# Two feed-forward stages: normalised rows in two buffers, the second pair's rows made in the middle of the first pair's up-projection

### What is the reference?

```python
ln_out = layernorm(x, ln3_s, ln3_b)           # over the 256 channels
mlp_out = gelu(ln_out @ w1 + b1) @ w2 + b2    # 256 -> 1024 -> 256
return x + mlp_out
```

### What does the change do?

The normalised rows (`hT`, its high and its low part) get a second buffer, chosen by the parity of the pair. TensorE's first up-projection is cut into two halves of four tiles, and the transposes of pair 1 stand between them. ScalarE makes the rows of pair 1 between the gelu of the first four and of the last four tiles of pair 0. In the loop the order stays the same; only the buffer alternates. No product, activation or transfer is added or dropped.

```diff
-        hT, (hT_hi, hT_lo) = sb.split(f"m{stage}_hT", [P, KC, PT])
+        hT, (hT_hi, hT_lo) = sb.split(f"m{stage}_hT", [P, 2, KC, PT])
...
-            def rows_lo(p):
+            def rows_lo(p, par):
                 gp.wait_ge(hT_hi_ok, p + 1)
-                gp.tensor_tensor(hT_lo[:, :, :], hT, hT_hi[:, :, :], ALU.subtract).then_inc(hT_ok, 1)
+                gp.tensor_tensor(hT_lo[:, par, :, :], hT[:, par, :, :], hT_hi[:, par, :, :], ALU.subtract).then_inc(hT_ok, 1)
...
-            rows_lo(0)
+            rows_lo(0, 0)
             gp.wait_ge(w_hi_ok, 3)
             gp.tensor_tensor(w2_lo[:, :, :], w2, w2_hi[:, :, :], ALU.subtract).then_inc(w2_ok, 1)
-            rows_lo(1)
+            rows_lo(1, 1)
             hidden_lo(0, 0)
...
-            def up(p):
+            def up(p, par, blocks=range(NF)):
                 pe.wait_ge(hT_ok, p + 1)
-                for f in range(NF):
+                for f in blocks:
...
             ln_transpose(0)
-            up(0)
+            up(0, 0, range(NF // 2))
             ln_transpose(1)
+            up(0, 0, range(NF // 2, NF))
             over_steps(pe, body)
...
-            layer_norm(0)
+            layer_norm(0, 0)
             core.wait_loaded(act, stage, "w2")
             act.activation(w2_hi[:, :, :], w2, ACT.Copy).then_inc(w_hi_ok, 1)
-            activate(0, 0)
-            layer_norm(1)
+            activate(0, 0, range(NF // 2))
+            layer_norm(1, 1)
+            activate(0, 0, range(NF // 2, NF))
             hidden_hi(0, 0)
```

More of the change, by code:

```diff
@@ L1394, in body @@
                 if within(p, 2):
-                    rows_lo(p + 2)
+                    rows_lo(p + 2, par)
                 if within(p, 1):
                     hidden_lo(p + 1, 1 - par)
-            rows_lo(0)
+            rows_lo(0, 0)
             gp.wait_ge(w_hi_ok, 3)
             gp.tensor_tensor(w2_lo[:, :, :], w2, w2_hi[:, :, :], ALU.subtract).then_inc(w2_ok, 1)
-            rows_lo(1)
+            rows_lo(1, 1)
             hidden_lo(0, 0)
@@ L1425, in up @@
                         mm = split_product(pe, at, [w[:, k, f * P:(f + 1) * P] for w in (w1_hi, w1_lo)],
-                                           [h[:, k, :] for h in (hT_hi, hT_lo)], k == 0, k == KC - 1)
+                                           [h[:, par, k, :] for h in (hT_hi, hT_lo)], k == 0, k == KC - 1)
                     if f % 2:
@@ L1440, in body @@
                 if within(p, 1):
-                    up(p + 1)
+                    up(p + 1, 1 - par)
                 if within(p, 2):
@@ L1454, in _, with layer_norm @@
         def _(act):
-            def layer_norm(p):
+            def layer_norm(p, par):
                 act.wait_ge(lt_ok, p + 1)
                 for k in range(KC):
-                    done = act.activation(hT[:, k, :], bank[6][:, k * PT:(k + 1) * PT], ACT.Identity,
+                    done = act.activation(hT[:, par, k, :], bank[6][:, k * PT:(k + 1) * PT], ACT.Identity,
                                           scale=core.col(ln_s, k), bias=core.col(ln_b, k))
@@ L1461, in layer_norm, with activate @@
                 act.wait_ge(hT_raw, p + 1)
-                act.activation(hT_hi[:, :, :], hT, ACT.Copy).then_inc(hT_hi_ok, 1)
-            def activate(p, par):
-                for f in range(NF):
+                act.activation(hT_hi[:, par, :, :], hT[:, par, :, :], ACT.Copy).then_inc(hT_hi_ok, 1)
+            def activate(p, par, blocks=range(NF)):
+                for f in blocks:
                     if f % 2 == 0:
@@ L1480, in body @@
                 if within(p, 2):
-                    layer_norm(p + 2)
+                    layer_norm(p + 2, par)
                 if within(p, 1):
```

### What does the profiler show before the change?

One profiled execution on the slowest core, in us unless ns is written; L12 is line 12 of the kernel. 1 busy time (PEld: TensorE's weight loads), 2 busy tenths in 40 slices (PEclk: granted clock), 3 DMA queues, 4 the chain that ended last, 5 costly groups with the idle time before them and its releaser, 6 DMA issues. The chain is left out here.

```text
span 2133.1 us, 40585 instructions
## 1 busy us (share of the span) xinstructions
PE 1937.6 (91%) x15496; PEld 1698.7 (80%) x15496; DVE 1279.9 (60%) x2546; ACT 1076.3 (50%) x2920; POOL 511.7 (24%) x346
## 2 busy tenths in 40 slices
PE   6999996998999999999899999999988986899874
PEld 4677774997999999999689999999988984566653
DVE  6888886235555555555555555555552364888873
ACT  3787877544444334443453344434346543566653
POOL 3555453543200000000240000000005514223220
PEclk9999999999999999999999999999998997899986
DMA  5000001300000000002200000000030000000000
GB/s 189 2 2 2 2 2 42 118 1 6 6 6 5 0 5 5 5 5 89 75 6 1 6 5 5 5 0 5 28 91 1 1 1 1 1 11 6 10 7 10
DMA packets 29533, 40.72 MB, mean 19 GB/s; under 512 B 1922, under 2 KB 21476, under 8 KB 29156
## 3 DMA queue, kind: packets, MB, share of 16 engines
q1 hardware_dynamic: 29412, 39.06, 5.5%
HBM read 32.76 MB, written 2.10 MB: 16 GB/s over the span
## 5 line engine op out<-in xcount | busy, mean ns | idle before, releaser
L762 DVE TENSOR_TENSOR w_head_lo<-banks,w_head_hi 128x512 fp32r<-128x512 f32 x128 | 88.0, 691 | 252.5 <-ACT w_head_hi L674 244.9
L693 ACT ACTIVATE arena<-banks 128x512 f32<-128x512 f32 x128 | 69.5, 593 | 298.1 <-PE banks L551 298.1
L470 POOL TENSOR_TENSOR w_hT_lo<-arena,w_hT_hi 128x512 fp32r<-128x512 f32 x16 | 20.6, 1290 | 813.1 <-ACT w_hT_hi L648 813.1
L686 ACT ACTIVATE arena<-banks,arena 128x129 f32<-128x129 f32 x512 | 180.6, 374 | 40.1 <-DVE arena L742 40.0
L960 POOL TENSOR_TENSOR arena<-arena 128x1024 f32<-128x1024 f32 x64 | 150.7, 2378 | 161.9 <-DVE arena L1246 161.9
L674 ACT ACTIVATE w_head_hi<-banks 128x512 fp32r<-128x512 f32 x128 | 76.1, 597 | 191.6 <-PE banks L561 191.6
L1164 ACT ACTIVATE arena<-arena 128x128 f32<-128x128 f32 x512 | 162.6, 394 | 1.8 <-DVE arena L1255 1.7
L116 PE MATMUL banks<-w_kv_lo,w_hi 128*128 128x256 f32 x512 | 147.1, 287 | 9.9 <-DVE arena L728 9.9
L116 PE MATMUL banks<-w_wo_lo,w_head_hi 128*128 128x256 f32 x512 | 148.6, 290 | 1.3 <-DVE w_head_lo L762 1.3
L118 PE MATMUL banks<-w_kv_hi,w_hi 128*128 128x256 f32 x512 | 147.0, 287 | 0.0
L117 PE MATMUL banks<-w_kv_hi,w_lo 128*128 128x256 f32 x512 | 146.9, 287 | 0.0
(11 more groups left out here) (299 smaller groups left out, 5696.4 us busy)
## 6 DMA issues: line engine op xcount, KB each, us to landing
arena<-in_L_xattn_wq SPq DMA_DIRECT2D x8, 512.0 KB, 4.8
arena<-in_L_xattn_wk SPq DMA_DIRECT2D x8, 512.0 KB, 5.8
arena<-in_L_xattn_wv SPq DMA_DIRECT2D x8, 512.0 KB, 6.6
arena<-in_L_xattn_wo SPq DMA_DIRECT2D x8, 512.0 KB, 9.4
arena<-ctx_t SPq DMA_DIRECT2D x16, 256.0 KB, 2.5
x<-in_x SPq DMA_DIRECT2D x4, 512.0 KB, 6.5
ctx_t<-in_ctx_t SPq DMA_DIRECT2D x1, 2048.0 KB, 11.7
arena<-in_L_xattn_w SPq DMA_DIRECT2D x2, 1024.0 KB, 12.8
```

Of the source, the lines that this page charges most:

```text
L686: done = act.activation(prob[:, b, i, :], score_tile(c, j), ACT.Exp, scale=SCALE, bias=shift[:, b, i:i + 1], accum_out=total[:, b, i:i + 1])
L693: act.activation(probT[:, b, :, :], bank[5 + b][:, :].rearrange("p (h q) -> p h q", h=HG), ACT.Copy).then_inc(probT_ok, 1)
L762: dve.tensor_tensor(head_lo[:, two, :], bank[5 + half][:, :].rearrange("p (h t) -> p h t", h=2), head_hi[:, two, :], ALU.subtract).then_in ...
```

### What were the times without the change?

| | |
|---|---|
| time, median of 3 (lowest to highest) | 2133.93 us (2133.77 to 2134.12) |
| time of the profiled execution | 2134.8 us |
| its span | 2133.1 us |
| TensorE (PE) busy | 1937.6 us, 91% |
| VectorE (DVE) busy | 1279.9 us, 60% |
| ScalarE (ACT) busy | 1076.3 us, 50% |
| GpSimd (POOL) busy | 511.7 us, 24% |
| mean granted clock of TensorE | 0.957 of full speed |

### Faster or slower?

The kernel needs nearly the same time, 0.42% less.

The changed kernel takes 2123.74 us (median of 5 runs, 2123.26 to 2126.92) against 2133.93 us before (median of 5 runs, 2132.68 to 2134.51): 10.2 us less. The ratio worked out from all these runs is 0.9958 (9.0 us) with a 95% interval of 0.9945 to 0.997, so the change is worth between 6.4 and 11.7 us. The profiled execution took 2125.11 us, its span is 2123.4 us, and the mean granted clock is 0.960 (before 0.957).

What follows compares the result with a forecast made beforehand. The prediction took TensorE to bound the kernel where the change acts. Its terms, 2 x 2.87 + 2.8 + 1.4 = 9.9 us, taken from 2133.9 us, gave 2124.0 us, range 2121.0 to 2128.4.

Steps and rivals of the forecast that it cites:

- the whole gain at the start of the two feed-forward stages: Both feed-forward stages: the change acts on the start alone, where TensorE sits idle for 3.41 us; nothing later takes the gain away.
- 2.87 us per stage: Start of each stage: rows after two gelu pairs let the second up-projection start at 1612.63 us, 2.87 us earlier.
- a wait of 0.5 us: Ahead of the second up-projection in each stage: about 0.5 us of TensorE's 3.41 us wait remains.
- The clock: Products behind the 3.4 us wait, run at 1.2 GHz: full clock gives back 2.8 us (first stage) and 1.4 us (second).
- The short wait: Second up-projection: no clock drop behind 0.5 us, as products elsewhere keep full pace after a wait of 0.81 us.
- The other case: Second up-projection: the clock falls behind the short wait as well, so 5.7 us remain and the time is 2128.2 us.
- The strongest way to a slower kernel: First down-projection: delayed gelu and remainders hold it over 3 us per stage while the clock still drops, ending near 2135 us.
- TensorE runs back to back except at the start: Both feed-forward stages: TensorE runs without gaps, one 128x256 product per 0.12 us, except at the start.

### Why was the prediction right, and where its sizes were off?

**Where the time was expected.** The prediction placed the whole gain at the start of the two feed-forward stages and nothing in the steady part. The traces agree: from the first product of a stage to the transposes of its third pair of token blocks the stages went from 20.25 to 14.81 us and from 19.41 to 14.55 us, and the stretches between and behind them grew by 0.15 and 0.14 us.

**The main cause.** ScalarE makes the normalised rows of the second pair of token blocks after two of the four gelu pairs, and no longer after all four. That cuts TensorE's wait ahead of the second up-projection from 3.41 to 0.56 us in each stage (2 x 2.85 = 5.7 us), and a wait that short no longer lowers TensorE's clock, which gives back another 4.1 us. With the rows alone put back behind all the gelu tiles, and the second buffer and the early transposes kept, the wait was 3.85 us and the kernel took 2134.0 us, a ratio of 1.0007 to before. The prediction counted 2.87 us per stage and a wait of 0.5 us, from the spacing of ScalarE's instructions; 2.85 and 0.56 us were measured.

**The clock.** The prediction took 2.8 and 1.4 us for the products that ran at 1.2 GHz behind the wait. The second up-projections went from 8.56 to 5.86 us and from 7.29 to 5.86 us, that is 2.70 and 1.43 us less, at a granted clock of 1.00 (2.4 GHz). That this share is a matter of idle time and not of anything else in the change was shown with the kernel before: with 25 useless products in the wait, and the rows as late as ever, the two took 5.86 and 5.85 us at a granted clock of 1.00, and the kernel took 2128.0 us, 4.5 us less than before (2.1 to 7.0). The Trainium skill, TensorE: Matmul & The Clock Gate, section "What's actually happening", says that "the default state is throttled, and activity releases the throttle". By that rule products count as activity even if nobody reads what they give, and the trace agrees: the clock behind them was at 1.00.

**The short wait.** The prediction expected no fall of the clock behind 0.5 us, since a wait of 0.81 us elsewhere had none. The second up-projection of both stages ran at 1.00 throughout. The other case, a fall behind the short wait too, which would have left 5.7 us and 2128.2 us, did not come. It was nearer than the prediction let it seem: with the rows made after three of the four gelu pairs the wait was 1.98 us, and the clock did fall, though later and for 1.47 us of lost time per stage, and that kernel took 2127.5 us, 4.3 us less than the kernel before (1.7 to 6.6).

**What could have eaten the gain.** The strongest way to a slower kernel was said to be gelu and remainders that come too late for the first down-projection. They come just in time. In the second stage of the changed kernel GpSimd's four remainders start at 1608.00 us and take 5.05 us, until 1613.05 us; the first product of the down-projection starts at 1613.31 us, directly behind the third pair's transposes and with no wait:

```profile
1608.00 5.05 POOL L1391 TENSOR_TENSOR ml_mlp_gT_lo<-arena,ml_mlp_gT_hi 128x512 fp32r<-128x512 f32 x4 [0.96 <-ACT ml_mlp_gT_hi L1476]
```

```profile
1612.95 0.60 PE L1413 MATMUL banks<-ident,arena 128*128 128x128 f32 x4
1613.31 0.36 PE L116 MATMUL banks<-ml_mlp_w_lo,ml_mlp_gT_hi 128*128 128x256 f32 x1
```

TensorE does wait for such remainders once in each stage, for 0.81 us at the last pair, before and after the change alike. So the prediction's words that TensorE runs back to back except at the start are not exact, but this wait is no part of the difference.

**The sum.** 9.9 us were forecast, the traces show 10.3 us at the stage starts, and the medians differ by 10.2 us: 2124.0 us were forecast and 2123.74 us measured. The closeness of the last figure is in part luck. The term that the forecast left out is the first up-projection with its transposes, where TensorE starts at the low clock and gets the high one on the way (mean granted clock 0.70 to 0.76), at a moment that is not fixed: 8.28 us before and 8.39 after in the first stage, 8.71 and 8.13 us in the second, a net gain of 0.5 us. The change has no part in it as far as the rows show: the kernel before with the useless products in its wait took 8.25 and 8.12 us for this part, whose work is as before, and the changed kernel with the rows put back took 8.26 and 8.63 us. Against this gain stand 0.6 us lost in small parts elsewhere in the profiled executions. The ratio of all runs stands for 9.0 us, with an interval of 6.4 to 11.7 us, and can't confirm tenths.

### What carries over to other kernels?

At the head of a pipeline, look for the engine that makes the next operand only after it has finished all of the present one; moving that piece forward by two gelu pairs, with a second buffer to make it safe, took 2.85 us off the wait in each stage here. Price such a wait on TensorE by its length plus the slow products behind it, read from the granted clock of the stretch that follows: here a wait of 3.41 us cost 4.8 to 6.1 us, one of 1.98 us cost 3.5 us, and one of 0.56 us cost only itself. Where a wait can't be shortened, the products behind it can still be kept fast by giving TensorE something to do: 25 useless products in each wait brought back 4.1 us in the traces and 4.5 us in the medians (2.1 to 7.0), with no change to the order of the other work.

### What did the runs show of the hardware that was not expected?

The clock need not be low yet when work begins again. Behind 1.98 and 1.99 us of idle time the first four or five products ran at 2.4 GHz, and the fall to 1.2 GHz came 0.7 to 0.8 us into the work, when TensorE was busy again, in both stages alike. The stretches of 3.39 and 3.35 us behind the fall ran at a granted clock of 0.51 and 0.50.

The length of the slow stretch behind one and the same kind of wait differs. The second up-projection took 8.56 us in the first and 7.29 us in the second stage behind a wait of 3.41 us, and 8.32 and 8.55 us behind one of 3.85 us, where the full clock needs 5.86 us. The Trainium skill, TensorE: Matmul & The Clock Gate, section "What's actually happening", calls the count of slow matmuls variable from run to run and tells not to fit a model to one count; the rows here agree, as far as stages and kernels that differ a little can show it. The 2.8 and 1.4 us of the forecast were read from one execution, and another may have others.

The last part of the program, far from the change, took differing times too. From the third pair's transposes of the second feed-forward stage to the end of the span it took 510.31 us before and 510.45 us after, but 508.77 us with the rows put back behind all gelu tiles, 507.81 us with the wait filled and 507.95 us with the rows after three gelu pairs. In a stretch of 50 us within it, 400 us behind those transposes, the granted clock was 0.86 before and after the change, and 0.95, 0.94 and 0.94 in the other three. These three were run together, and no trace of the kernel before was taken beside them, so whether the kernel or the occasion makes the difference is open. The 25 runs of the kernel before beside them reached from 2128.96 to 2137.42 us. Both are a reason to take the size of a gain of some microseconds from the stretch that was changed as well as from the whole.
